# An embedding kernel with a rebuilt head: order of mask rounds, first tiles, second weight and second encoding

**Profiler page.** The page is one execution under the profiler, slowest core; times in us unless marked ns, Lnnn a source line. Parts: engine busy times, 40 slices in busy tenths (PEclk is TensorE's granted clock), DMA queues, the critical chain, the costliest instruction groups (busy, mean ns, idle before and its releaser), DMA issues.

```text
span 1031.2 us, 14744 instructions
## 1 busy us (share of the span) xinstructions
PE 947.7 (92%) x4658; PEld 466.2 (45%) x4658; DVE 693.9 (67%) x1549; ACT 455.6 (44%) x780; POOL 373.4 (36%) x492
## 2 busy tenths in 40 slices
PE   3393589999999999999999999999999999999998
PEld 2151344544544454445445444544545444444443
DVE  6979978676677668676766776586768454444432
ACT  3783453434444444444444444444434455354321
POOL 3899689750192048007401910570084000000000
PEclk9997599999999999999999999999999999999999
DMA  8750122223222333332222224233222233322512
GB/s 270 257 148 13 28 66 63 67 62 67 62 67 61 77 69 88 73 74 66 61 66 61 66 61 94 58 82 87 61 61 62 62 79 90 78 62 62 123 42 62
DMA packets 184548, 81.39 MB, mean 79 GB/s; under 512 B 171840, under 2 KB 175040, under 8 KB 184512
## 3 DMA queue, kind: packets, MB, share of 16 engines
q1 hardware_dynamic: 184512, 80.94, 32.2%
HBM read 18.00 MB, written 20.97 MB: 38 GB/s over the span
## 4 chain that ended last, share of the span: by engine, by line
PE 47%; DVE 21%; ACT 10%; issue 8%; POOL 6%; DMA 4%; SPq 2%; DVEq 0%; ACTq 0%; POOLq 0%
PE psB L418 8%; PE psB L420 8%; PE psB L419 8%; PE psA L402 6%; PE psA L404 6%; PE psA L403 6%; DVE s L819 4%; DMA h_rows_lo<-s_lo 3%; DVE hrow L965 3%; PE psT L437 3%; ACT z L610 3%; DVE prod L811 2%; DVE s_lo L826 2%; DVE prod L807 2%; SPq L276 1%
## 5 line engine op out<-in xcount | busy, mean ns | idle before, releaser
L402 PE MATMUL psA<-w_hi,s_hi 128*128 128x512 f16 x640 | 243.6, 381 | 1.9 <-DVE w_lo L789 1.8
L404 PE MATMUL psA<-w_hi,s_lo 128*128 128x512 f16 x640 | 243.2, 380 | 0.0
L403 PE MATMUL psA<-w_lo,s_hi 128*128 128x512 f16 x640 | 243.2, 380 | 0.0
L418 PE MATMUL psB<-w_hi,z_hi 128*128 128x512 f16 x624 | 237.7, 381 | 3.7 <-DVE w_lo L789 3.7
L419 PE MATMUL psB<-w_lo,z_hi 128*128 128x512 f16 x624 | 237.7, 381 | 0.0
L420 PE MATMUL psB<-w_hi,z_lo 128*128 128x512 f16 x624 | 237.7, 381 | 0.0
L580 ACT ACTIVATE s_hi<-s 128x256 f16<-128x256 f32 x160 | 66.3, 414 | 236.5 <-DVE s L819 235.1
L610 ACT ACTIVATE z<-hrow,row_mean 128x1024 f32<-128x1024 f32 x80 | 91.9, 1148 | 137.6 <-DVE row_mean L946 69.5
L1284 POOL TENSOR_TENSOR zg<-zp,ones 128x80 f32<-128x80 f32 x16 | 6.1, 384 | 352.9 <-PE psT L437 352.8
L953 DVE SCALAR_TENSOR_TENSOR hrow<-psB,ws,hrow 128x512 f32<-128x512 f32 x80 | 59.7, 746 | 84.0 <-PE psB L420 83.8
L826 DVE TENSOR_TENSOR s_lo<-s,s_hi 128x256 f16<-128x256 f32 x160 | 85.3, 537 | 29.4 <-ACT s_hi L580 29.4
(11 more groups left out here) (207 smaller groups left out, 1335.4 us busy)
## 6 DMA issues: line engine op xcount, KB each, us to landing
out<-hrow SPq DMA_DIRECT2D x39, 512.0 KB, 3.1
tok<-in_L_attn_weight SPq DMA_DIRECT2D x8, 512.0 KB, 6.6
tok<-in_L_ffn_w_ortho SPq DMA_DIRECT2D x6, 512.0 KB, 4.2
w_hi<-in_L_ffn_base_packed SPq DMA_DIRECT2D x1, 2048.0 KB, 10.7
s<-in_L_attn_mask SPq DMA_DIRECT2D x3, 512.0 KB, 7.6
z_parts<-in_L_attn_mask SPq DMA_DIRECT2D x3, 512.0 KB, 6.2
idx<-in_x_txt SPq DMA_DIRECT2D x8, 129.0 KB, 3.3
idx<-in_x_txt SPq DMA_DIRECT2D x8, 128.0 KB, 3.2
```

Source lines behind the costliest of these rows:

```text
L402: pe.matmul(psA[:, h, :], hi, wh, start=(k == 0), stop=False)
L403: pe.matmul(psA[:, h, :], hi, wl, start=False, stop=False)
L404: mm = pe.matmul(psA[:, h, :], lo, wh, start=False, stop=(k == KT - 1))
L418: pe.matmul(psB[:, h, :], z_cols[0][:, k, :], wh, start=(k == 0), stop=False)
```

**Timings so far.**

| what | value |
| --- | --- |
| median of 3 runs (lowest, highest) | 1034.31 us (1033.8, 1036.01) |
| the profiled execution: time, span | 1032.88 us, 1031.2 us |
| busy TensorE, VectorE, ScalarE, GpSimd | 947.7, 693.9, 455.6, 373.4 us |
| TensorE busy in 0:20, 20:40, 40:60, 60:80 us | 7.28, 7.16, 10.89, 18.13 us |
| TensorE busy in 80:100, 100:120, 120:140, 140:160 us | 6.40, 8.41, 17.29, 17.20 us |
| granted TensorE clock in those eight stretches | 1.00, 1.00, 1.00, 1.00, 0.74, 0.50, 0.82, 0.91 |
| VectorE busy in those eight stretches | 12.20, 20.00, 17.59, 15.24, 18.75, 17.92, 19.86, 13.97 us |

**Reference program.**

```python
h = tok_ref(log_dt, x, B, inv_A_real, A_imag, 1024)               # (8, 128, 1024): exponential kernels
h = concatenate([h, txt_ref(char_codebook, x_txt)], axis=1)       # (8, 512, 1024): trigram codes, decayed sums
h = h + layernorm(h) @ (weight * block_mask(mask)).T              # weight, mask 1024 x 1024, 32 x 32 blocks
h = h + layernorm(h) @ (dequant(base_packed, scales) + w_ortho).T # second weight, 1024 x 1024
```

**Patch.** The mask and weight loads of four rounds are issued ahead of the token parameters, with six mask buffers in place of three. The eight mask rounds stand by themselves; the first half batch is encoded in the loop that transposes the first weight. Tiles 0 and 1 both take their first layer, residual and second normalisation before the second weight is transposed, tile 1 in `psB`. Nibbles are flipped and shifted behind the first weight's loop. Two of the eight encoding steps of the second half batch stand in the second weight's loop, six behind it, beside the second layer of tile 1. The token groups stand one batch later: group g in batch g + 1, the last three two tiles apart. GpSimd's large exponential waits for the second layer of tile 1, whose operands lie in `U`. The diff, cut:

```diff
+    LEAD = 4
+    HEAD_SLOTS = (10, 13)
...
-        MB = 3
-        mk = [s32[1][:, :, :].rearrange("p a b -> p (a b)").bitcast(I32),
-              z_parts[:, :, :].rearrange("p a b -> p (a b)").bitcast(I32),
-              w2[1][:, 0:2, :].rearrange("p a b -> p (a b)").bitcast(I32)]
+        MB = 6
+        mk = [w2[1][:, 2 * n:2 * n + 2, :].rearrange("p a b -> p (a b)").bitcast(I32) for n in range(4)] + \
+             [s32[1][:, :, :].rearrange("p a b -> p (a b)").bitcast(I32),
+              z_parts[:, :, :].rearrange("p a b -> p (a b)").bitcast(I32)]
...
 
         def group_of(g, j):
 
-            if isinstance(g, int) and g >= NB - 1:
-                return NB - 1 if (g, j) == (NB - 1, 1) else None
-            return g if j == 3 else None
+            if not isinstance(g, int):
+                return g - 1 if j == 3 else None
+            return {(NB - 2, 1): NB - 3, (NB - 2, 3): NB - 2, (NB - 1, 1): NB - 1}.get((g, j))
 
         def whole(eng, tile):
 
-            for j in range(TILES):
+            for j in range(2, TILES):
                 tile(0, j)
-            with eng.Fori(1, NB - 1) as g:
+            with eng.Fori(1, NB - 2) as g:
                 for j in range(TILES):
                     tile(g, j)
-            for g in range(NB - 1, NBT):
+            for g in range(NB - 2, NBT):
                 for j in range(TILES):
                     tile(g, j)
...
             load_idx(0, 1)
-            load_w1(0)
+            for r in range(LEAD):
+                load_w1(r)
 
             for n, v in enumerate((inv_A_real, A_imag)):
...
+            sp.wait_ge(hot_ready, 1)
+            load_idx(1, 0)
+            turn_z(0, (z_hi, z_lo))
+            turn_z(1, z_last)
+            sp.wait_ge(hrow_ready, 2)
+            for half in range(2):
+                sp.wait_ge(lo_ready, KT + 4 * half + 4)
+                sp.sem_inc(turn_allowed, 1)
+                turn_h(1, half)
...
                     .then_inc(mask_spread, 1)
-                if r == 0:
+                if r == LEAD:
                     turn_parameters()
-                if r < KT - 1:
-                    gather(0, r + 1, 0)
             pe.wait_ge(mask_read, KT)
             pe.wait_ge(w1_squared, KT)
...
-            turn_weights(0, lambda r: w1_nat[:, r, :], lambda m: None, lambda h, k: product1(0, h, k))
-
-            def before_w2(slot):
-                def step(m):
-                    if m % KT == 0:
-                        pe.wait_ge(w2_built, 4 * (m // KT) + 4)
-                    if m == 2:
-                        pe.wait_ge(h1_ready, 4)
-                    if m in (7, 11):
-                        slot(2 + m // 11)
-                return step
+
+            def encoded_product(h, k):
+
+                if h == 0:
+                    pe.wait_ge(hi_ready, k + 1)
+                    pe.wait_ge(lo_ready, k + 1)
+                product1(0, h, k, psA)
+
+            def next_gather(m):
+
+                if m < KT - 1:
+                    gather(0, m + 1, 0)
+
+            turn_weights(0, lambda r: w1_nat[:, r, :], lambda m: None, next_gather, encoded_product)
+
+            for h in range(2):
+                layer1(0, 1, 1, h, psB)
+            spread_sum(1, sq8[:, :], psT)
+
+            def before_w2(m):
+
+                if m % KT == 0:
+                    pe.wait_ge(w2_built, 4 * (m // KT) + 4)
+                if m == 2:
+                    pe.wait_ge(h1_ready, 4)
+
+            def second_gather(m):
+
+                if m in HEAD_SLOTS:
+                    gather(1, HEAD_SLOTS.index(m), 1)
+
+            pe.wait_ge(w_scaled[1], 1)
+            pe.wait_ge(z_turned, 32)
+            turn_weights(1, w2_nat, before_w2, second_gather, lambda h, k: product2(h, k, (z_hi, z_lo)))
+            rest = KT - len(HEAD_SLOTS)
+            for h in range(2):
+                layer2(1, h, z_last, lambda k: gather(1, len(HEAD_SLOTS) + rest * h // 2 + k // 2, 1)
+                       if k % 2 == 0 and k // 2 < rest // 2 else None)
...
             act.wait_ge(w_scaled[0], 1)
             for m in range(2 * KT):
-                if m == 5:
-                    rows_high(0, 0, 0, 0, 0)
-                elif m == 8:
-                    ortho_square(0)
-                elif m == 11:
-                    std(0, 0, 0)
-                elif m == 13:
-                    ortho_square(1)
+                if m < KT - 1:
+                    gathered(m + 1)
+                if m < KT:
+                    high(m, 0, m, scanned, m)
+                if m in (4, 7, 11, 13):
+                    ortho_square((4, 7, 11, 13).index(m))
                 weights_high_part(0, w1, m)
-            for r in range(2, 6):
+            rows_high(0, 0, 0, 0, 0)
+            ortho_square(4)
+            std(0, 0, 0, spare)
+            rows_high(0, 0, 1, 1, 1)
+            ortho_square(5)
+            std(1, 0, 0, spare)
+            std(0, 1, 1, spare)
+            normalised(0, 0)
+            for r in range(6, KT):
                 ortho_square(r)
+            act.wait_ge(base_ready, 1)
+            act.activation(zr, tmp[0], ACT.Sin)
+            act.activation(zi, tmp[0], ACT.Sin, scale=0.5).then_inc(sines, 1)
+            std(1, 1, 1, spare)
+            act.wait_ge(w_scaled[1], 1)
+            for m in range(2 * KT):
+                weights_high_part(1, w2, m)
+                if m == 2:
+                    normalised(1, 1)
+                if m in HEAD_SLOTS:
+                    gathered(KT + HEAD_SLOTS.index(m))
+                if m - 1 in HEAD_SLOTS:
+                    d = HEAD_SLOTS.index(m - 1)
+                    high(KT + d, 1, d, scanned, KT + d)
+            for d in range(len(HEAD_SLOTS), KT):
+                gathered(KT + d)
+                high(KT + d, 1, d, scanned, KT + d)
...
 
 
-            def between_encoding(r):
-                def step(s):
-
-                    if s == 0:
-                        dve.wait_ge(mask_spread, r + 1)
-                        after(dve, masked, r - 1)
-                        dve.tensor_scalar(bmask[:, r % 2, :], psA[:, r % 2, 0:32], 0.0, None, ALU.is_gt)\
-                            .then_inc(mask_read, 1)
-                    elif r < KT - 1:
-                        mask_sum(r + 1)
-                return step
-
+            mask_sum(1)
             for r in range(KT):
-                encode(0, r, 0, None, between_encoding(r))
+                dve.wait_ge(mask_spread, r + 1)
+                after(dve, masked, r - 1)
+                dve.tensor_scalar(bmask[:, r % 2, :], psA[:, r % 2, 0:32], 0.0, None, ALU.is_gt)\
+                    .then_inc(mask_read, 1)
+                if r < KT - 2:
+                    mask_sum(r + 2)
                 dve.wait_ge(mask_read, r + 1)
                 dve.wait_ge(ld_w[r], 16)
                 wr = w1_nat[:, r, :].rearrange("p (b w) -> p b w", w=32)
...
                                          in1=bmask[:, r % 2, :].unsqueeze(2).to_broadcast([P, 32, 32]),
                                          op0=ALU.mult, op1=ALU.mult, accum_out=sums[:, r:r + 1])\
                     .then_inc(masked, 1)
-                low(r, 0, r)
                 dve.wait_ge(masked, r + 1)
                 dve.tensor_scalar(nmean[:, r:r + 1], sums[:, r:r + 1], -1.0 / D, None, ALU.mult)\
                     .then_inc(mean_ready, 1)
+            encode(0, 0, 0, None)
+            one_hot(1, 1)
+            dve.wait_ge(ld_sc, 16)
+            dve.tensor_scalar(sc28[:, :], sc[:, :], 2.0 ** -28, None, ALU.mult).then_inc(nibbles, 1)
             weight_scale(0)
...
+                if m < KT - 1:
+                    dve.wait_ge(scanned, m + 1)
+                    encode(0, m + 1, 0, None)
+                if m < KT:
+                    low(m, 0, m)
+
+            def flip_nibbles():
+
+                dve.wait_ge(ld_pk, 16)
+                dve.tensor_scalar(w2hi_i, w2hi_i, 0x88, None, ALU.bitwise_xor).then_inc(nibbles, 1)
 
...
 
+            def second_encode(d):
+                encode(1, d, 1, None)
+
+            def between_w2(m):
+
+                if 1 <= m <= 4:
+                    build(3 + m)
+                elif m == 7:
+                    z_low(1)
+                elif m == 13:
+                    finish(0, 0, 0)
+                if m - 1 in HEAD_SLOTS:
+                    second_encode(HEAD_SLOTS.index(m - 1))
+                elif m - 2 in HEAD_SLOTS:
+                    d = HEAD_SLOTS.index(m - 2)
+                    low(KT + d, 1, d)
+
+            weights_low(0, w1, between)
+            flip_nibbles()
+            rows_low(0, 0, 0)
+            statistics(0, 0)
+            low_nibbles()
+            normalise(0, 0, rowcoef[:, 0:1])
+            residual(0, 0, 0)
+            residual(0, 0, 1)
+            statistics(1, 0)
+            rows_low(1, 1, 1)
+            statistics(0, 1)
+            high_nibbles()
+            normalise(1, 0, None)
+            build(0)
+            build(1)
+            normalise(0, 1, rowcoef[:, 1:2])
```

(97 more changed lines are left out.)

123 lines of the change are left out of this document (28 added, 95 removed).

**After the run.** The kernel now needs 0.84% more time.

| kernel | median | lowest, highest | ratio to before, interval | profiled execution: time, span |
| --- | --- | --- | --- | --- |
| before (4 runs) | 1034.14 us | 1033.8, 1036.01 | | 1032.88, 1031.2 us |
| after (4 runs) | 1043.96 us | 1042.13, 1044.71 | 1.0084 [1.0071, 1.0097] | 1044.25, 1042.5 us |

A forecast was written before the change was run, and what follows sets the result against it. TensorE was taken to bound the steady state, VectorE to pace the head before it. An earlier third tile (5.4 us), the slow clock (about 1) and a GpSimd wait (1.1) were summed as 6 to 7 us gained: 1028 us, range 1019 to 1037.

The forecast's parts named there:

- The times of the head: Before the third tile: mask rounds end near 38 us, first weight's transposes start near 42, third tile starts at 149.5 us.
- The way to the other side: Encoding steps in both new places take 4 us or more, not 3; kernel takes 1038 us; chance of slower 0.17.
- The moment to beat: Third tile's start before, 144.4 us, plus 10.5 us for tile 1's second layer: 154.9 us; 5.4 us gained.
- The slow clock at tile 2: At the third tile's start the slow clock goes, gaining about 1 us more.
- The spaced groups: Token groups set further apart take away a 1.1 us wait on GpSimd.
- GpSimd ready in time: GpSimd, held until tile 1 is through, should still be ready in time; no cost counted.

**Why the prediction was wrong.**

The prediction was 1028 us, faster by 6 to 7 us; the kernel takes 1043.96 us, slower by 8.7 us by the ratio. Two things went wrong: the credit for doing tile 1's second layer ahead did not show in the time, and a cost that had no term came on top. The main cause of the measured slowdown is none of its terms: the change takes batch 6 (four tiles) out of the hardware loop and writes it out as straight-line code, because two token groups now stand two tiles apart in it. Three pairs of runs give its price. Writing out batch 6 in the kernel before, with no other edit, cost 5.6 us [3.4, 7.8]; its trace shows 4.2 us more in tiles 24 to 30, and 4.0 us more ahead of tile 2, which stay unexplained. Putting the batch back into the loop in the changed kernel gave 11.3 us, of which 3.6 us belong to a token slot that this run left out, so 7.7 us (give or take 1.8). Two further versions, both with GpSimd let go early, that differ only in the groups' places and this loop and do the same work lie 6.3 us apart (give or take 4.2). In the last two pairs GpSimd's busy time in tiles 24 to 30 falls too, from 88.2 to some 56 us; only the first changes nothing but the loop. With the batch in the loop the changed kernel stands at 1032.99 us, ratio 0.9975 [0.9963, 0.9987]; with the 3.6 us of the missing slot added, 1.0 us above the kernel before, give or take 1.2: no gain, and no clear loss.

How written-out code costs time is read from the DMA view: a packet of the instruction queue falls among the transposing transfers that bring a tile's rows. Tiles 24, 26 and 28 of the eight kernels measured make 24 cases. In the 15 with such a packet the first transfer lands in 4.8 to 5.1 us and TensorE waits 1.62 to 2.35 us; in the nine without one it lands in 3.2 to 3.3 us and TensorE waits 0.44 to 0.89 us. The cleanest pair is tile 26 of the kernel before and of the same kernel with batch 6 written out, with GpSimd idle beside both: the wait is 0.71 us without a packet and 1.62 with one. Where GpSimd works beside the tile, the late rows cost more: VectorE's residual row takes 2.83 us in place of 2.10, and TensorE waits 2.33 us in place of 0.52. In the kernel before there is no packet from 320 to 740 us, all passes of the loop; its written-out batch 7 had none among the transposes of tile 28 and waited 0.45 us there. So the price depends on where the packets fall. No run put a packet into an unchanged instruction list, so this link rests on the rows and not on an experiment of its own; the price of the straight-line batch does not hang on it. The waits are not the whole of that price either: in the kernel before with batch 6 written out they grew by 2.8 us and the stretch by 4.2 us, and some 1.5 us, an estimate from the starts of the matmuls, went to a stretch at half clock behind one of the waits.

The Trainium skill ("Runtime: NRT & Kernel Launch", Instruction fetch mechanics) says that the sequencer fetches the instruction stream in 16 KiB blocks by a DMA queue of its own, and that crossing a block costs "one DMA tail-bump, mostly hidden". The trace agrees with the transfers (one of 0.02 MB at the late tile), but not with the hiding: of tiles with GpSimd at work beside them, the one at 731 us in the changed kernel waits 2.33 us with the transfer, and tile 24 of the kernel before 0.52 us without.

Step by step:

- **The times of the head: right to within 4.1 us.** The prediction had the first transposes at 42, the first weight's loop ending at 76, the second weight's first low part at 106, its loop ending at 131 and tile 2 at 149.5 us. The trace has 44.3, 78, 105.5, 127 and 145.4 us. The way to the other side that it named, encoding steps of 4 us or more, did not come about: behind the second weight's loop a step takes 2.57 us, forecast at 3.
- **The moment to beat: the first step that failed.** The prediction put tile 2's start before at 144.4 us, added 10.5 us for tile 1's second layer, which the change does ahead, and called 154.9 us the moment to beat. By that account the changed kernel led by 9.5 us at tile 2. One tile later it led by 0.5 us: tile 3's first layer starts at 167.93 us, before at 168.41. The layer had not been a debt at that place. It had filled the time in which tile 2 passes from its last residual through statistics, normalisation and split to the next encoding step, 158.8 to 166.8 us on VectorE; without it TensorE waits 7.8 us there. With the layer put back where it was, the kernel takes 1044.28 us, the same as without (ratios 1.0082 and 1.0084, to within 2.6 us), so none of the 10.5 us shows in the time. GpSimd's large exponential started 27.6 us later in that run, as it waits for the layer, so this bounds the credit less tightly than the figures say.
- **The slow clock at tile 2: wrong.** The prediction counted 1 us for its going. It stayed: after four matmuls of 0.38 to 0.43 us tile 2 has seven of 0.63 us, where before it had six of them at its very start. And after the wait of 6.27 us tile 3, too, starts with matmuls of 0.63 us. The granted clock from tile 2 to tile 8 is 0.95, before 0.99.
- **The spaced groups: wrong sign, the second step that failed.** They were counted as 1.1 us gained, from a wait for GpSimd (the terms named add up to 7.5 us with it, where the sum says 6 to 7). That wait, 1.15 us before, did go. What the groups' places did to the loop was put at nothing, and it cost the 5.6 to 7.7 us told above.
- **GpSimd ready in time: for its own groups, but perhaps not without harm.** Held until tile 1 is through, it is busy for 93.7 of the 102 us from 143 to 245, before 66.9. In this stretch and just behind it stand waits of 1.51 and 3.77 us for VectorE's products, before 0.59 and 1.18. With the 22 steps of the large exponential cut to one instruction the longest of them falls to 1.4 us and tiles 2 to 8 shorten by 4.5 us in the trace; the median falls by only 1.8 us, give or take 3.1. And the wait of 3.77 us is not GpSimd's alone: an instruction packet lies among that tile's transposing transfers, the first of which takes 4.9 us to land (before, with a packet as well, 3.7). So what GpSimd's late work costs stays open; by the 1.0 us that are left without the straight-line batch it is the smaller part of the loss.

**What to carry to other kernels.**

Work that is moved ahead of the steady state is a gain only if the engine finds other work in the place it leaves: before crediting it, follow the next tile's serial chain and see whether the moved work was what hid it. When an edit breaks the pattern of a hardware loop, price the passes that become straight-line code as a cost of its own, above all where transposing transfers feed the bounding engine, and look in the trace for where the instruction packets fall, as that moves with the code. And sum a forecast one tile beyond the change, at a point where both kernels have done the same work.

**What the runs showed of the hardware.**

Straight-line code is not free even in a kernel that TensorE bounds: one packet of 0.02 MB on the instruction queue went with a landing time of 4.8 to 5.1 us for a transposing transfer that takes 3.2 to 3.3 us otherwise (15 and nine tiles of eight kernels).

A wait of 2.3 us can cost TensorE its full clock, and need not. In 14 of those 15 tiles TensorE waited 2.28 to 2.35 us. In seven of them five to seven matmuls behind the wait ran at half clock, 0.63 us each in place of 0.38, with a granted clock of 0.94 over the tile; in the other seven none did.

A busy GpSimd slows VectorE by more than had been expected. With GpSimd let go as early as before the change and busy for 38.1 of the 40 us from 90 to 130, a build step of the second weight (512 columns, two operands) took 1.20 to 2.02 us, against 0.75 us with GpSimd idle, and tile 2 opened 11.9 us later, at 157.29 us instead of 145.38. The Trainium skill ("SBUF — State Buffer", Who interferes with whom) says that a VectorE instruction with two inputs in SBUF contends with a GpSimd instruction that reads SBUF, through a port pair that one of them holds alone at a time. The trace agrees, with these times for the same instruction.
